# Token lists of two sparse mixtures from bf16 one-hots, eight blocks at a time, and four moved steps in a delta-rule stage

### What is the reference?

```python
# L0_ffn: each token goes to the one expert of 8 with the largest logit
routing_indices = argmax(hidden_states @ router_w.T)
...
# L1_attn: a gated delta rule over the 64 tokens of a sequence, 8 heads of 64
h = silu(conv(rms(x)));  q, k, v = h @ Wq, h @ Wk, h @ Wv;  q, k = q / |q|, k / |k|
s = s * alpha[..., None]
s = s + (beta * kt)[..., None] * (vt - kt @ s)[:, :, None, :]
out = qt @ s
y = x + (rms(out) @ Wo) * gate;  z = rms(y);  y = y + silu(z @ Wff1) * (z @ Wff3) @ Wff2
...
# L1_ffn: each token goes to the two experts of 8 with the largest probability
topv, topi = top_k(softmax(z @ rW + rb), 2)
x + sum(w[e] * (gelu(z @ W1[e] + b1[e]) @ W2[e] + b2[e]) for e in topi)
```

### Which lines change?

In both mixtures the loop over blocks becomes a loop over chunks of eight blocks. For a chunk DVE writes the eight one-hots over positions in one tensor_tensor with broadcast operands, the eight over tiles in a second (`in_tile`), both in bf16, and multiplies the second by the block's number in a third. ACT multiplies the same `in_tile` by the token's number within a block (1 to 128) with its `scale` operand. The two digits stand side by side in `at_tile`, so PE's matmul has 2·TL columns, in bf16; DVE then puts them together, 128 times the first plus the second. Two chunks of buffers take the place of four blocks. A new `block_no` is made once from `ids`. moe1 is shown; moe0 has the same edits with `NT // 8` chunks.

In the delta stage nothing is computed in another way. On PE the bias matmuls go into `f_cb(0)`, `t_zz` goes behind `ax(2)`, `t_dn` behind `values`. On ACT `t_zz` goes behind `w_out(2)`, the norm is cut in four steps that alternate with the four copies of `w_out(3)`, the table load for Silu goes behind these, and the wait for constants goes into the first norm. On POOL the three first memsets change places. DVE's order stays.

```diff
                     # sparse_moe1, PE
                     for k in range(2 * NT):
-                        pe.wait_ge(s["placed"], k + 1)
-                        pe.matmul(bank[3][:, 0:TL], at_pos[:, k % 4, :], at_tile[:, k % 4, :], start=k == 0, stop=k == 2 * NT - 1)\
+                        pe.wait_ge(s["placed"], k // 8 + 1)
+                        pe.wait_ge(s["placed_low"], k // 8 + 1)
+                        pe.matmul(bank[3][:, 0:2 * TL], at_pos[:, k // 8 % 2, k % 8, :],
+                                  at_tile[:, k // 8 % 2, k % 8, :, :].rearrange("p a n -> p (a n)"), start=k == 0, stop=k == 2 * NT - 1)\
                             .then_inc(s["listed"], 1)
                     # ACT, after preload_act_table(ACT.Gelu)
+                    for c in range(NT // 4):
+                        act.wait_ge(s["in_tile"], c + 1)
+                        act.activation(at_tile[:, c % 2, :, 1, :], in_tile[:, c % 2, :, :], ACT.Copy, scale=ids[:, 0:1])\
+                            .then_inc(s["placed_low"], 1)
                     # DVE
+                    dve.tensor_scalar(block_no[:, :], ids[:, :], ids[:, 0:1], 1.0 / 128, ALU.subtract, ALU.mult)
...
-                    for k in range(2 * NT):
-                        n, i = divmod(k, NT)
-                        if k >= 4:
-                            dve.wait_ge(s["listed"], k - 3)
-                        dve.tensor_scalar(at_pos[:, k % 4, :], seq[:, :], part[:, 0, n, i:i + 1], None, ALU.is_equal)
-                        dve.tensor_scalar(at_tile[:, k % 4, :], seq[:, 0:TL], part[:, 1, n, i:i + 1], ids[:, k:k + 1],
-                                          ALU.is_equal, ALU.mult).then_inc(s["placed"], 1)
+                    for c in range(NT // 4):
+                        if c >= 2:
+                            dve.wait_ge(s["listed"], 8 * (c - 1))
+                        positions = seq[:, :].unsqueeze(1).to_broadcast([128, 8, 128])
+                        tiles = seq[:, 0:TL].unsqueeze(1).to_broadcast([128, 8, TL])
+                        n, i = divmod(8 * c, NT)
+                        dve.tensor_tensor(at_pos[:, c % 2, :, :], positions, part[:, 0, n, i:i + 8].unsqueeze(2).to_broadcast([128, 8, 128]), ALU.is_equal)
+                        dve.tensor_tensor(in_tile[:, c % 2, :, :], tiles, part[:, 1, n, i:i + 8].unsqueeze(2).to_broadcast([128, 8, TL]), ALU.is_equal)\
+                            .then_inc(s["in_tile"], 1)
+                        dve.wait_ge(s["in_tile"], c + 1)
+                        dve.tensor_tensor(at_tile[:, c % 2, :, 0, :], in_tile[:, c % 2, :, :],
+                                          block_no[:, 8 * c:8 * c + 8].unsqueeze(2).to_broadcast([128, 8, TL]), ALU.mult)\
+                            .then_inc(s["placed"], 1)
...
-                    link(dve.tensor_copy(row[:, :], bank[3][:, 0:TL]))
+                    link(dve.tensor_scalar(row[:, :], bank[3][:, 0:TL], 128.0, None, ALU.mult))
+                    link(dve.tensor_tensor(row[:, :], row[:, :], bank[3][:, TL:2 * TL], ALU.add))
                     # delta, PE
                     def f_cb(g):
+                        if g == 0:
+                            pe.wait_ge(s["row_w"], 1)
+                            for j in range(HDP):
+                                last = pe.matmul(bank[0][64:96, 0:1], cnt_w[:, j, 0:32], bcol[:, j:j + 1], start=j == 0, stop=j == 3,
+                                                 skip_group_check=True)
+                            last.then_inc(s["bias_ps"], 1)
...
-                        if it == -2:
-                            pe.wait_ge(s["row_w"], 1)
...
+                        if core:
+                            ax(it, 2)
                         if tail:
                             t_zz(it - 1)
                         if core:
-                            ax(it, 2)
                             products(it, 3, 0, 1)
...
+                        if core:
+                            values(it)
                         if tail:
                             t_dn(it - 1)
-                        if core:
-                            values(it)
                     # delta, ACT: f_nrm(g, n) is step n of the norm, each behind a semaphore of the one before
-                    act.wait_ge(s["const_set"], 1)
...
+                        if core:
+                            w_out(it, 2)
                         if tail:
                             t_zz(it - 1)
                         if core:
-                            w_out(it, 2)
                             x_out(it, 2)
-                        if front:
-                            f_nrm(it + 1)
+                        for n in range(4):
+                            if core:
+                                w_out(it, 3, n)
+                            if front:
+                                f_nrm(it + 1, n)
                         act.preload_act_table(ACT.Silu)
-                        if core:
-                            w_out(it, 3)
                         if tail:
                             t_silu(it - 1, 0)
```

More of the change, by code:

```diff
@@ L1230, in _ @@
                     dve.wait_ge(s["listed"], NT)
-                    link(dve.tensor_copy(row[:, :], bank[5][:, 0:TL]))
+                    link(dve.tensor_scalar(row[:, :], bank[5][:, 0:TL], 128.0, None, ALU.mult))
+                    link(dve.tensor_tensor(row[:, :], row[:, :], bank[5][:, TL:2 * TL], ALU.add))
                     link(dve.scalar_tensor_tensor(row_free[:, :], row[:, :], 0.0, spare[:, :], ALU.is_equal, ALU.mult))
@@ L1273, in _ @@
                             dve.bn_aggr(mv_all[:, i, :], st[:, i, :])
-            run_stage("moe0", "constants moments log_var rstd_guess z z_t_ps z_stored z_t logits one_hot tri counts placed listed rows experts "
+            run_stage("moe0", "constants moments log_var rstd_guess z z_t_ps z_stored z_t logits one_hot tri counts in_tile placed placed_low listed rows experts "
                       "zs_t_ps zs_t gate gate_up silu hidden hidden_t_ps hidden_t down out_evac dve", body)
@@ L1742, in sparse_moe1 @@
             run_stage("moe1", "constants diagonal moments log_var guessed var2 z z_t_ps z_stored z_t logits b1_ps b1 b2_ps b2 shifted "
-                      "exp one_hot tri counts placed listed rows experts zs_t_ps zs_t up pre hidden hidden_t_ps hidden_t down "
+                      "exp one_hot tri counts in_tile placed placed_low listed rows experts zs_t_ps zs_t up pre hidden hidden_t_ps hidden_t down "
                       "out_evac mixed x_t_ps x_t dve", body)
@@ L2329, in _ @@
                         core, front, tail, ahead = 0 <= it < NG, 0 <= it + 1 < NG, it >= 1, 0 <= it + 2 < NG
-                        if it == -2:
-                            pe.wait_ge(s["row_w"], 1)
-                            for j in range(HDP):
-                                last = pe.matmul(bank[0][64:96, 0:1], cnt_w[:, j, 0:32], bcol[:, j:j + 1], start=j == 0, stop=j == 3,
-                                                 skip_group_check=True)
-                            last.then_inc(s["bias_ps"], 1)
                         if it == 0:
@@ L2472, in t_rstd, with w_out @@
                         act.activation(yr[:, :], yr[:, :], ACT.Exp, scale=-0.5).then_inc(s["y_rstd"], 1)
-                    def w_out(g, l):
-                        for hp in range(HDP):
+                    def w_out(g, l, *hps):
+                        for hp in hps or range(HDP):
                             act.wait_ge(s["w_ps"], 20 * g + HDP * (l - 1) + hp + 1)
```

77 lines of the change are left out of this document (50 added, 27 removed).

### Where does the old version spend its time?

The page is one execution under the profiler, slowest core; times in us unless marked ns, Lnnn a source line. Parts: engine busy times, 40 slices in busy tenths (PEclk is TensorE's granted clock), DMA queues, the critical chain, the costliest instruction groups (busy, mean ns, idle before and its releaser), DMA issues. The chain is left out here.

```text
span 2744.9 us, 74079 instructions
## 1 busy us (share of the span) xinstructions
PE 2295.5 (84%) x31128; PEld 1616.2 (59%) x31167; DVE 1626.1 (59%) x4371; ACT 973.7 (35%) x1918; POOL 780.8 (28%) x884
## 2 busy tenths in 40 slices
PE   7899998899878864889999999999999886966775
PEld 4666666666666631366666565665666746655553
DVE  4455555555455366577778787868664713468444
ACT  3334344434322353234343434343434331320222
POOL 0101010101004671325252424343342300110774
PEclk9788889989857977799999999999999975555886
DMA  4000000000020222000000000000000002010114
GB/s 158 9 1 9 9 3 7 5 1 1 1 73 30 62 84 107 17 3 25 3 25 3 22 7 21 6 22 7 3 6 3 7 1 95 2 32 6 52 52 121
DMA packets 42506, 75.80 MB, mean 28 GB/s; under 512 B 5988, under 2 KB 27244, under 8 KB 39620
## 3 DMA queue, kind: packets, MB, share of 16 engines
q1 hardware_dynamic: 35140, 56.63, 6.0%
q0 software_dynamic: 7040, 14.43, 1.8%
HBM read 46.73 MB, written 24.31 MB: 26 GB/s over the span
## 5 line engine op out<-in xcount | busy, mean ns | idle before, releaser
L2733 DVE COPY_PREDICATED delta_neg_a_and_p_t<-delta_level_int,bank 128x256 f32<-128x256 uint8 x384 | 179.6, 538 | 69.5 <-PE bank L2245 68.7
L2269 PEld LDWEIGHTS bank<-delta_inverse,delta_neg_a_and_p_t 64*64 64x64 f32 x5120 | 177.1, 145 | 46.3 <-issue 45.8
L2269 PE MATMUL bank<-delta_inverse,delta_neg_a_and_p_t 64*64 64x64 f32 x5120 | 200.0, 233 | 0.0
L2637 POOL TENSOR_TENSOR delta_scaled_beta_k<-delta_scaled_beta_k,delta_decays 128x256 f32<-128x256 f32 x160 | 124.1, 776 | 227.2 <-issue 168.4
L683 POOL TENSOR_TENSOR attn_probs<-attn_probs,attn_row_sum 128x512 f32<-128x512 f32 x64 | 65.3, 1042 | 394.4 <-DVE attn_row_sum L766 394.4
L2477 ACT ACTIVATE delta_two_less_ax<-bank 128x512 f32<-128x512 f32 x160 | 94.1, 597 | 206.5 <-PE bank L2269 206.2
L303 PE MATMUL bank<-attn_z_self_t,weights_sb 128*128 128x256 f32 x512 | 149.7, 443 | 15.2 <-DVE attn_cross_values L741 11.5
L2245 PE MATMUL bank<-weights_sb,delta_scaled_beta_k 64*64 64x64 f32 x6144 | 125.1, 224 | 29.0 <-DVE delta_neg_a_and_p_t L2733 23.4
L312 PE MATMUL bank<-attn_w_value_out,attn_z_self_t 128*64 128x512 f32 x512 | 144.4, 690 | 2.1 <-DVE attn_z_value_out L706 1.4
L2245 PEld LDWEIGHTS bank<-weights_sb,delta_scaled_beta_k 64*64 64x64 f32 x6144 | 107.1, 136 | 63.5 <-issue 30.6
L750 DVE TENSOR_REDUCE attn_row_max<-bank 128x8 f32<-128x512 f32 x128 | 82.5, 686 | 91.9 <-PE bank L392 62.4
(11 more groups left out here) (537 smaller groups left out, 5229.2 us busy)
## 6 DMA issues: line engine op xcount, KB each, us to landing
delta_drives<-front_drive SPq DMA_DIRECT2D x7, 1024.0 KB, 3.8
weights_sb<-in_w_moe_dram SPq DMA_DIRECT2D x1, 4352.0 KB, 15.1
z_rows<-moe_z_all SPq DMA_DIRECT2D x16, 256.0 KB, 2.3
delta_odd_spikes<-delta_drives SPq DMA_DIRECT2D x4, 1024.0 KB, 5.0
weights_sb<-moe_outs SPq DMA_DIRECT2D x8, 512.0 KB, 7.2
weights_sb<-delta_drives SPq DMA_DIRECT2D x3, 1024.0 KB, 5.0
weights_sb<-in_w_delta_dram SPq DMA_DIRECT2D x1, 2816.0 KB, 9.9
weights_sb<-in_ctx_tok_dram SPq DMA_DIRECT2D x8, 264.0 KB, 5.9
```

The source lines that it names most:

```text
L2269: last = pe.matmul(out_[rows(sg), u], AP[rows(sg), hp, eo, b4, 0, :], X[rows(sg), hp, u], start=False, stop=True, skip_group_check=True)
L2637: pool.tensor_tensor(r_[:, :, 0, :], r_[:, :, 0, :], a_[:, :, 1, 0:1].to_broadcast([128, T // (2 * c), c]), ALU.mult)
L2733: last = dve.copy_predicated(second(AP[:, hp, eo, :, :, :].rearrange("p b i n -> p (b i) n"), c), m_, PAIR[hp % 2][eo][:, :].rearrange("p ...
```

### How long did it take before?

| | us |
|---|---|
| runs, not profiled | 2731.29, 2738.21, 2749.0 (median 2738.21) |
| the profiled execution | 2746.7 |
| its span, first to last instruction | 2744.9 |
| mean granted clock of PE | 0.850 |
| PE busy | 2295.5 (84%) |
| PEld busy | 1616.2 (59%) |
| DVE busy | 1626.1 (59%) |
| ACT busy | 973.7 (35%) |
| POOL busy | 780.8 (28%) |

### What happened to the run time?

The kernel now needs 1.6% less time.

The kernel after takes 2700.59 us (median of 10 runs, 2690.1 to 2711.93). The kernel before, run beside it on the same chip, takes 2746.61 (10 runs, 2731.29 to 2756.57). The ratio is 0.984, 95% interval 0.9815 to 0.9865, so the gain is 37 to 51 us. Run once more beside other kernels, it came to 2701.66 and 0.9849 (0.9817 to 0.988).

What follows compares the result with a forecast made beforehand. It took PE to bound the delta stage, with DVE pacing part of each iteration, and PE and DVE both busy in the list loop. Delta 23 plus lists 9 gave 32 off 2738.2: 2706 us, range 2686 to 2731 (own 2694 to 2718).

Steps and rivals of the forecast that it cites:

- Lists: List loops of both mixtures: three tensor_tensors per eight blocks gain 5.1 us in moe1 and 4.0 in moe0, together 9.
- The tail: End of the list loop: ACT 0.85 and PE 1.9 start the row 2.0 us behind the loop, not 1.1: +0.9.
- Rival D: List loops, slower: by the element-rate rule they lose 46 and 19 us instead of gaining 9; 2780 us, chance 0.01.
- Start: Delta stage's start: au no longer waits behind the constants, ACT's 7.1 us wait goes; 6 gained, bounds 2 to 7.
- t_zz and values: Delta stage: t_zz behind ax(2) gains 5.2 us, t_dn covering the values copy 6.7, iterations 1 to 6; iteration 7 1.35 + 2.2.
- Norms: ACT's norms between copies: the 2.7 us stall at ax(3) only moves to products(4) in iterations 0 to 5; iteration 6 gains 2.8.
- Rival A: Delta stage: the stall at ax(3) is on the path after all, 16 us more gain; 2690 us, chance 0.13.
- I take off 1 for the clock: Delta stage: its terms sum to 24 us; 1 is subtracted for the clock, leaving 23.
- rival B: Delta stage, less gain: slow clock behind the moved stall falls on products(4) and xw(3), costing 12 us; 2721, chance 0.21.
- rival C: Delta stage, slower: low clock in f_bk joins that behind the moved stall, 8.6 us lost an iteration; 2758, chance 0.05.

Runs made afterwards that it cites:

- three_back: Kernel after with three steps undone together: bias matmuls and constants at the start, t_zz before ax(2), t_dn before values; 2734.92 us, ratio 0.9965 to before.
- the four: Profiles sharing the delta stage of after: that kernel twice, before with the delta edits alone, after with other bf16 list loops; 2700.59, 2701.66, 2712.78, 2694.53 us.
- no_norm: Kernel after with the norm step undone: ACT makes whole norm and table load before the four copies of w(3); 2710.84 us, ratio 0.9884 to before.
- split2_no_norm: Kernel after with DVE's membrane chain cut earlier, masked and scale of two pairs before t_hidden(0), and the norm step undone; 2702.87 us, 0.985 to before.
- lists_alone: Kernel before with the new list loops alone, delta stage as before; 2734.33 us, ratio 0.9982 to before.

### Why was the prediction right or wrong?

- **Lists**, forecast 9, measured 10.3 from the first one-hot to the finished row. The prices held: 1.23, 0.74 and 0.75 against 1.22, 0.74 and 0.74, ACT's 0.77 against 0.75, loops of 20.65 and 8.2 us. The tail was over-sized: PE's last eight matmuls take 1.19 and not the 1.9 that I scaled from a 256-column matmul at half clock. That row's 0.42 is the time of one matmul from start to end; here eight follow each other 0.15 apart, and their ends overlap. The row comes 0.3 and 0.2 us later behind the loop than before, not 0.9. Rival D falls: the new instructions take the 1.05 ns an element forecast, but the old pair was paid for mostly by instruction and not by element (its tensor_scalars took 0.30 for 39 elements and 0.31 for 71).
- **Start**, forecast 6, measured 7.2, just above the upper bound: PE's wait went from 33.6 to 26.0, ACT's 7.09 for au is gone, and neither cb nor the norm sums waited for the bias.
- **t_zz and values**, forecast 11.9 in iterations 1 to 6; by three_back 12.1 of idle time, 13.8 against the mean of the four. Both steps do what the prediction says. In iteration 7, forecast 3.55, the stretch from the first diag to the first o takes 112.0 and 114.1 in the old orders and 107.1 to 111.0 in the four, 4.3 less in the mean. Its idle time alone fell by 6.1 (15.7 to 9.5), while busy time rose by 1.9: the wait for masked 28 us into the iteration went from 6.6 to between 3.9 and 5.1, but in three of the four profiles it ends at the same moment as before. There DVE sets the pace, and a slower PE only waits less.
- **Norms**, forecast 0 in iterations 0 to 5, with bounds of 0 to 2.7 in each. The stall moved to the place named. no_norm is 4.2 longer in iterations 1 to 5, so the step may be worth up to that; one profile does not show it. In iteration 6, forecast 2.8, no_norm takes 138.2 and the four 134.8 to 137.6, 2.4 less in the mean. Rival A's total, a gain of 48, is nearer to the measured 46 than the forecast is. Its mechanism falls all the same: the stall stands at products, and without the step the six iterations lose 6.6 against the mean of the four (9 to 10 in the runs), not 16. split2_no_norm shows that A's price was too low besides: a stall of 2.7 that is on PE's path costs about 4.9 an iteration here (29.2 in six).
- **Sum and clock.** In the six iterations the prediction's terms are 11.9 + 2.8 = 14.7. The mean length is 853.3 with the old orders (before and lists_alone) and 834.6 in the four, 18.7 less: 15.3 of idle time (60.4 to 45.1) and 3.4 of busy time (793.0 to 789.5). That the idle part comes so near to the sum is partly luck, as the two columns trade. What failed is the step "I take off 1 for the clock": busy time did not rise. The fall of 3.4 is not clear of the noise (786.7 to 793.3 in the four, 790.5 and 795.4 before). Iteration 0, which the forecast leaves at nothing, is 2.6 shorter in the mean and shorter in each of the four, 2.0 of it busy time (116.2 and 117.4 before, 114.5 to 115.2 after). To which edit that belongs stays open; no_norm has it too, and three_back loses 1.5 of it.

I had worked out where the slow stretch behind the moved stall would fall (rival B) and found a loss. In f_bk it is a gain: in iteration 4 its end lay in the 4 us at 0.51 before, and now it runs at full clock. Its mean clock in iterations 1 to 5 is 0.94 to 1.00 in the four, against 0.79 to 1.00 in before and lists_alone. In its place there are two slow stretches, one right behind the moved stall and one behind f_bk:

```profile
1743.00:1748.00 5.00, 4.43 (x129) 4.22 (x124) 5.00 (x12) 0.60 (x1) 4.44 (x7) 0.66 0.02 5
1748.00:1754.00 6.00, 6.00 (x15) 1.91 (x17) 4.74 (x8) 1.19 (x2) 0.29 (x2) 0.99 0.02 4
1754.00:1758.00 4.00, 4.00 (x67) 3.33 (x66) 3.52 (x16) 0.61 (x2) 0.00 (x0) 0.59 0.00 0
```

Over the whole of iteration 4 the two balance: PE is busy for 132.4 us, against 133.0 in before and 131.7 in lists_alone. So B's loss is not there, and rival C, the same mechanism with a larger loss, falls with it.

The parts by length: 7.2 at the start, 18.7 in the six iterations, 4.3 in iteration 7, 2.6 in iteration 0 and 10.3 for the lists make 43.1, within the measured 37 to 51. The forecast's 32 lacks 5.0 in the six iterations (4.4 of it the clock), 2.6 in iteration 0, 0.8 in iteration 7, and 1.2 each at the start and in the lists. Why the clock fell more favourably can't be read from these profiles. In iteration 0 every profile shows it; that it was a gain of 3.4 in the six iterations and not 0 is likely and not shown.

### What carries over to other kernels?

Split a stretch into idle and busy time of the bounding engine to see where an order waits, but judge the order by the length, and from several profiles. Here the profiles of one order differ by 3.7 in idle and 6.6 in busy time, against each other, and by 2.9 in length. A stall that moves without shrinking names the engine to shorten next; here moving ten small DVE steps and the masks of two pairs was worth 28 us, as much as all the delta edits by themselves, and only with that did the norm step pay for its whole stall. Neither change alone showed what the two are worth together. When a wait is covered by another engine, look at what the cover lets become late (the silu here), because it is what you meet first when the cover goes.

### What did the runs show of the hardware that I had not expected?

The small membrane steps (128x32) take 0.22 us alone and about 1 us while POOL multiplies (DVE, then POOL, in iteration 4 of the kernel after):

```profile
1724.43 1.04 DVE L2828 SCALAR_TENSOR_TENSOR delta_membrane<-weights_sb 128x32 f32<-128x32 f32 x1
1725.50 0.96 DVE L2826 SCALAR_TENSOR_TENSOR weights_sb<-delta_membrane,weights_sb 128x32 f32<-128x32 f32 x1
...
1731.06 0.22 DVE L2826 SCALAR_TENSOR_TENSOR weights_sb<-delta_membrane,weights_sb 128x32 f32<-128x32 f32 x1
```

```profile
1723.36 4.03 POOL L2700 TENSOR_TENSOR delta_kq_squared<-weights_sb 128x512 f32<-128x512 f32 x4 [14.10 <-PE bank L2180]
...
1730.63 0.31 POOL L2683 TENSOR_TENSOR delta_decays<-delta_decays 128x32 f32<-128x32 f32 x1
```

From 1723.36 to 1730.94 POOL squares (four in 4.03, 1.01 each) and scales. The first DVE steps follow each other in its pace, 1.0 us apart; 11 of the 51 small instructions are through by then, and the other 40 take 0.26 each. At 0.26 the 11 would take 2.9 us and not 6.6, so the 26 steps would end 3.8 us earlier, about the length of the moved stall. The Trainium skill (SBUF — State Buffer, "Who interferes with whom") says that only the port pair shared by DVE and GpSimd causes contention, and that it is an exclusive lock. The pace of 1.0 us fits such a lock. So does the rest of the delta stage in this trace: of its 756 small instructions, the 617 beside which no POOL instruction ran all took 0.21 to 0.24, and of the 139 others 48 took over 0.3, the longest 1.80. No run here moved the POOL work away, so that it is the cause is likely and not shown.
